# Late weights loaded one by one behind the DMA transposes, their splits moved, and the first transposes issued before the whole stack has landed

**Profile.** The page is one execution under the profiler, slowest core; times in us unless marked ns, Lnnn a source line. Parts: engine busy times, 40 slices in busy tenths (PEclk is TensorE's granted clock), DMA queues, the critical chain, the costliest instruction groups (busy, mean ns, idle before and its releaser), DMA issues.

```text
span 591.2 us, 11676 instructions; the slowest of 8 cores (587.1 to 591.2 us)
## 1 busy us (share of the span) xinstructions
PE 522.8 (88%) x4378; PEld 354.5 (60%) x4378; DVE 470.6 (80%) x900; ACT 428.0 (72%) x733; POOL 322.9 (55%) x222
## 2 busy tenths in 40 slices
PE   6974699999998798875999999989999789999994
PEld 4553466666667675454666676645675556666662
DVE  4892599999858997684988989756337879899987
ACT  4475499999836444686998989766626989999970
POOL 1051988888753894729676955026032358383431
PEclk8996699999999899987999999999999889999999
DMA  7979486757512340991231322100019775655442
GB/s 248 197 153 230 91 165 104 167 90 171 93 73 90 108 160 3 138 110 35 76 70 73 72 86 58 72 2 1 2 26 134 107 105 130 126 90 73 72 73 72
DMA packets 102535, 58.31 MB, mean 99 GB/s; under 512 B 86608, under 2 KB 93520, under 8 KB 102224
## 3 DMA queue, kind: packets, MB, share of 16 engines
q1 hardware_dynamic: 102480, 57.58, 47.2%
HBM read 26.10 MB, written 1.05 MB: 46 GB/s over the span
## 4 chain that ended last, share of the span: by engine, by line
PE 56%; DVE 16%; issue 8%; ACT 7%; DMA 7%; POOL 3%; SPq 3%; DVEq 0%; POOLq 0%; ACTq 0%
PE bank_tr L917 18%; PE bank_sc L500 11%; PE bank_sc L908 9%; PE bank_o L964 9%; PE bank_o L924 5%; DMA q_cat<-pt 4%; DVE probs L1336 4%; SPq L452 3%; ACT probs L1210 2%; PE bank_tr L1003 2%; DVE probs L1563 2%; DVE pt L1393 2%; DVE pt L600 2%; ACT pt L1174 1%; DVE pt L609 1%
## 5 line engine op out<-in xcount | busy, mean ns | idle before, releaser
L1336 DVE CUSTOM_DVE_ANT_0 probs<-bank_sc,ring_adj 128x1024 f32<-128x1024 f32 x168 | 203.2, 1216 | 5.0 <-PE bank_sc L908 4.8
L1210 ACT ACTIVATE probs<-probs,low_units 128x1024 f32<-128x1024 f32 x168 | 192.3, 1145 | 20.4 <-DVE low_units L1336 15.1
L917 PE MATMUL bank_tr<-ident,probs 128*128 128x128 f32 x1248 | 175.8, 284 | 23.1 <-ACT pt L1174 13.9
L917 PEld LDWEIGHTS bank_tr<-ident,probs 128*128 128x128 f32 x1248 | 145.9, 145 | 70.2 <-issue 20.0
L1393 DVE COPY pt<-bank_tr 128x512 f32<-128x512 f32 x152 | 104.5, 688 | 37.8 <-PE bank_tr L917 36.1
L908 PE MATMUL bank_sc<-k_cat,q_cat 96*128 96x512 f16 x384 | 115.3, 390 | 13.1 <-DVE low_units L1336 5.2
L1174 ACT ACTIVATE pt<-bank_tr 128x512 f32<-128x512 f32 x168 | 97.5, 586 | 23.4 <-PE bank_tr L917 22.7
L964 PE MATMUL bank_o<-pt,v_sb 128*32 128x256 f32 x1216 | 102.6, 390 | 0.8 <-ACT pt L1174 0.8
L924 PE MATMUL bank_o<-pt,v_parts 128*32 128x256 f16 x480 | 66.5, 278 | 12.1 <-DMA pt<-w_down 9.9
L924 PEld LDWEIGHTS bank_o<-pt,v_parts 128*32 128x32 f16 x480 | 41.1, 97 | 44.2 <-issue 39.1
L908 PEld LDWEIGHTS bank_sc<-k_cat,q_cat 96*128 96x128 f16 x384 | 35.2, 100 | 33.1 <-issue 14.0
(11 more groups left out here) (131 smaller groups left out, 835.9 us busy)
## 6 DMA issues: line engine op xcount, KB each, us to landing
ring_adj<-in_adj SPq DMA_DIRECT2D x32, 512.0 KB, 5.1
q_cat<-pt SPq DMA_DIRECT2D x36, 128.0 KB, 6.4
...
x_sb<-in_x_rows SPq DMA_DIRECT2D x1, 1024.0 KB, 12.0
...
```

Source lines behind the costliest of these rows:

```text
L917: last = pe.transpose(bank_tr[:, turn.bank((*key, i)), q * P:(q + 1) * P], src[:, (4 * i + q) * P:(4 * i + q + 1) * P], ident[:, :])
L1210: act.activation(probs_slot(a, s), probs_slot(a, s), ACT.Exp, scale=-1.0, bias=lift_slot(s) if by_dma(a, s) else low_slot(s), accum_out=su ...
L1336: dve.tensor_tensor_reduce(probs_slot(a, u), bank_sc[:, 2 * (u % 2):2 * (u % 2) + 2, :], ring_adj[:, tile % 4, :], -1.0, BIG, ALU.add, ALU ...
```

**Starting point.**

- time of 3 runs: 593.58 us median (592.87 to 594.0)
- time of the profiled execution: 593.08 us
- its span on the slowest core, core 1: 591.2 us
- spans of all eight cores: 587.1 to 591.2 us
- busy on core 1: TensorE, VectorE, ScalarE, GpSimd: 88%, 80%, 72%, 55%
- mean granted TensorE clock on core 1: 0.960

**Task.**

```python
# layer 0: attention with a bias from the adjacency
scores = Q K^T / sqrt(32) + (a_i + c_j + b_g + log(adj + 1e-9))
x = softmax(scores) V + x
# layer 1: graph attention, one head
logits = q_i + k_j + (1 - adj) * -1e9;  masked = leaky(logits)
x = softmax(masked) feat + x
# layer 2: attention on layernorm(x), gates from adj, Wo, then feed-forward
x = x + attended @ Wo + bo;  x = x + gelu(layernorm(x) @ Wf1 + bf1) @ Wf2 + bf2
# layer 3: attention with log(clip(adj)), Wo, layernorm
x = layernorm(x + out @ Wo + bo)
```

**Patch.** It has four parts.

1. **SP's order at the start.** The wait for the whole stack ahead of adjacency tile 2 is gone. `sp_turn_unit` waits for the stack only at unit 8, and no longer at unit 0: the transposes of units 0 and 4 write where the stack does not read. (In attention 1 no transpose belongs to unit 8.) Tile 3 is issued behind the transposes of unit 0, the rows of biases behind those of unit 16, the late chunks one or two at a time behind those of units 4, 8, 12 and on, and `w_o` in attention 1, behind unit 4. ScalarE's logarithms of tiles 2 and 3 move from steps 6 and 14 to steps 11 and 15.
2. **Where chunks are split.** The order is now `fc`, `up`, `down`, `qkv1`, `qkv2`. Nine are split inside attention 0 (two after each of the units 24 and 40), the three of `qkv1` right behind its last adjacency tile, and none in the graph stage.
3. **`qkv2`** is loaded after attention 1 and split in the feed-forward block; TensorE waits for the first twelve chunks before layer 2 and for all fifteen before layer 3.
4. **Homes.** `split_p` of attention 0 lies in `w_o_both` and the slot of units 4, 12, ... in `w_qkv1`, both of which are filled later now.

```diff
-LOGS_AT = [{6: 0, 14: 1, 22: 2, 30: 3, 38: 4, 46: 5}, {10: 0, 15: 1, 27: 2, 32: 3, 40: 4, 44: 5},
+LOGS_AT = [{11: 0, 15: 1, 22: 2, 30: 3, 38: 4, 46: 5}, {10: 0, 15: 1, 27: 2, 32: 3, 40: 4, 44: 5},
@@ sp_turn_unit
-        elif u % 8 == 0:
+        elif u == 0:
             sp.wait_ge(pe_turn, turn.filled((a, "V", V_PIECES - 1)))
+        elif u == 8:
             for g, dmas in enumerate(CAT_DMAS):
                 sp.wait_ge(cat_in[g], 16 * (a + 1) * dmas)
@@ block.sync
             sp_stack_rest(sp, 0)
-            for g, dmas in enumerate(CAT_DMAS):
-                sp.wait_ge(cat_in[g], 16 * dmas)
             sp_load_adj(sp, 2)
-            sp_load_adj(sp, 3)
-            sp.dma_start(rows[:, :, :], t["rows"][LATER_ROWS:].partition_broadcast(P)).then_inc(rows_in, 16)
-            for i in range(LATE_SLOTS):
-                sp_load_late(sp, i)
-            sp.dma_start(w_o_both[:, :, :, :], t["w_o"]).then_inc(w_o_in, 16)
...
+            LATE_BEHIND = {4: (0,), 8: (1, 2), 12: (3, 4), 20: (5,), 28: (6, 7), 36: (8,), 44: (9, 10), 52: (11,)}
             for u in range(0, UNITS, 4):
                 sp_turn_unit(sp, 0, u)
-                if u % 8 == 4 and u >= 12:
-                    sp_load_late(sp, LATE_SLOTS + (u - 12) // 8)
+                if u == 0:
+                    sp_load_adj(sp, 3)
+                for i in LATE_BEHIND.get(u, ()):
+                    sp_load_late(sp, i)
...
+            sp.wait_ge(pe_pv, pvs_before[1] + GROUPS)
+            sp.wait_ge(pe_turn, turn.filled((1, "R", GROUPS - 1)))
+            for i in range(LATE_ENDS["qkv1"], len(LATE)):
+                sp_load_late(sp, i)
             sp_stack_first(sp, 3)
@@ block.gpsimd
+            LATE_SPLIT = {2: (0,), 4: (1,), 6: (2, 3), 8: (4,), 10: (5, 6), 12: (7,), 14: (8,)}
             for n in range(2 * GROUPS):
                 split_unit(0, 4 * n)
...
-                if n % 2 == 0 and n >= 2:
-                    split_late(range(n // 2 - 1, n // 2))
+                split_late(LATE_SPLIT.get(n, ()))
...
+            split_late(range(LATE_ENDS["down"], LATE_ENDS["qkv1"]))
             residual(6)
...
             for i in range(NT + 3, 2 * NT):
                 bias(i)
-                split_late(range(i - NT + 4, i - NT + 5))
-            split_late(range(12, len(LATE)))
             reciprocal_std(0, 0, 4)
...
                 add_row(2 * h + 1, R_BF2)
+            split_late(range(LATE_ENDS["qkv1"], len(LATE)))
             clip(3 * NT + 2)
```

More of the change, by code:

```diff
@@ L246 @@
 CHUNK = DC * D
-LATE = ([("fc", 0)] + [("qkv1", i) for i in range(3)] + [("up", i) for i in range(4)] + [("down", i) for i in range(4)]
+LATE = ([("fc", 0)] + [("up", i) for i in range(4)] + [("down", i) for i in range(4)] + [("qkv1", i) for i in range(3)]
         + [("qkv2", i) for i in range(3)])
@@ L266, in graph_layers @@
     vec = sb("vec", [P, NCOLS])
-    w_qkv = [sb(f"w_qkv{a}", [P, 3, 2, DC, D], F16) for a in range(2)]
+    qkv_bytes = sb("w_qkv1", [P, 3 * DC * D])
+    w_qkv = [sb("w_qkv0", [P, 3, 2, DC, D], F16),
+             qkv_bytes[:, :].bitcast(F16).rearrange("p (i s c n) -> p i s c n", i=3, s=2, c=DC)]
     w_qkv.append(w_qkv[0])
@@ L278, in graph_layers @@
     w_up = sb("w_up", [P, 2, DC, F], F16)
-    down_bytes = sb("w_down", [P, 2 * N])
-    w_down = down_bytes[:, :].bitcast(F16).rearrange("p (s f n) -> p s f n", s=2, f=FC)
+    w_down = sb("w_down", [P, 2, FC, D], F16)
     rows = sb("rows", [P, len(ROW_SOURCES) - LATER_ROWS, D])
@@ L326, in graph_layers @@
     split_p = [home.bitcast(F16).rearrange("p (s n) -> p s n", s=2)
-               for home in (down_bytes[:, N:2 * N], late_bytes, late_bytes)]
+               for home in (w_o_both[:, :, :, :].rearrange("p a c n -> p (a c n)"), late_bytes, late_bytes)]
     pt_parts = flat.bitcast(F16).rearrange("p (b u s m q) -> p b u s m q", b=2, u=8, s=2, m=NT)
@@ L384, in probs_slot @@
         if u % 8 == 4:
-            return down_bytes[:, 0:N] if a == 0 else spare[:, :]
+            return qkv_bytes[:, 0:N] if a == 0 else spare[:, :]
         return probs[:, u % PROBS, :]
@@ L667, in pair_done @@
                     sp_load_adj(sp, STACK[a] * NT + 2 * q + 4 + i)
+            LATE_BEHIND = {4: (0,), 8: (1, 2), 12: (3, 4), 20: (5,), 28: (6, 7), 36: (8,), 44: (9, 10), 52: (11,)}
             for u in range(0, UNITS, 4):
                 sp_turn_unit(sp, 0, u)
-                if u % 8 == 4 and u >= 12:
-                    sp_load_late(sp, LATE_SLOTS + (u - 12) // 8)
+                if u == 0:
+                    sp_load_adj(sp, 3)
+                for i in LATE_BEHIND.get(u, ()):
+                    sp_load_late(sp, i)
                 if u % 16 == 12:
                     pair_done(0, u // 16)
-            for q, late in enumerate(((11,), (12, 13), (14,), ())):
+                if u == 16:
+                    sp.dma_start(rows[:, :, :], t["rows"][LATER_ROWS:].partition_broadcast(P)).then_inc(rows_in, 16)
+            for q in range(PAIRS):
                 sp.wait_ge(v_low, UNITS + 2 * (q + 1))
@@ L678, in _ @@
                     sp_load_adj(sp, NT + 2 * q + 4 + i)
-                for i in late:
-                    sp_load_late(sp, i)
             sp_stack_first(sp, 2)
@@ L685, in _ @@
                     sp_turn_unit(sp, 1, u)
+                if u == 4:
+                    sp.dma_start(w_o_both[:, :, :, :], t["w_o"]).then_inc(w_o_in, 16)
                 if u % 16 == 12:
                     pair_done(1, u // 16)
+            sp.wait_ge(pe_pv, pvs_before[1] + GROUPS)
+            sp.wait_ge(pe_turn, turn.filled((1, "R", GROUPS - 1)))
+            for i in range(LATE_ENDS["qkv1"], len(LATE)):
+                sp_load_late(sp, i)
             sp_stack_first(sp, 3)
@@ L717, in split_late @@
                     hi, lo = (late_part(name, k, part) for part in range(2))
-                    if i == LATE_ENDS["down"]:
+                    if i == LATE_ENDS["qkv1"]:
                         pool.wait_ge(pe_turn, turn.filled((0, "V", V_PIECES - 1)))
@@ L821, in _ @@
                     split_v(0)
-                if n in (1, 3):
-                    bias(2 + n // 2)
-                if n % 2 == 0 and n >= 2:
-                    split_late(range(n // 2 - 1, n // 2))
+                if n in (2, 3):
+                    bias(n)
+                split_late(LATE_SPLIT.get(n, ()))
                 if n % 2 and n >= 5:
@@ L1106, in _ @@
             pe.wait_ge(v_x, X_DONE[1] - 1)
-            pe.wait_ge(late_split, len(LATE))
+            pe.wait_ge(late_split, LATE_ENDS["qkv1"])
             pe_xT_there(pe, dense, 2, 0)
@@ L1145, in _ @@
             pe_xT_there(pe, dense, 3, 0)
+            pe.wait_ge(late_split, len(LATE))
             pe_qk(pe, dense, 2, (0, 1))
@@ L1688 @@
     qkv = [[chunked(by_dim(w_q)), chunked(by_dim(w_k)), chunked(w_v)] for w_q, w_k, w_v in of_layer]
-    late = {"fc": chunked(a["L1_gnn_fc_w"].T), "qkv1": np.stack(qkv[1], 1), "up": chunked(a["L2_gnn_Wf1"]),
-            "down": chunked(a["L2_gnn_Wf2"]), "qkv2": np.stack(qkv[2], 1)}
+    late = {"fc": chunked(a["L1_gnn_fc_w"].T), "up": chunked(a["L2_gnn_Wf1"]), "down": chunked(a["L2_gnn_Wf2"]),
+            "qkv1": np.stack(qkv[1], 1), "qkv2": np.stack(qkv[2], 1)}
     vectors = [(by_dim(a[source]) if name[:2] in ("bq", "bk") else a[source]).reshape(-1)[-n * P:]
```

**Estimate beforehand.** TensorE bounds attention 0 after a start stalled by late transposes; VectorE paces the graph stage. Core 1: 16.1 + 4.5 + 3.5 + 0.2 - 0.3 = 24.0, span 567.2; core 4's 568.4 plus 1.9 gives 570.3, forecast 570.5 us, range 564.5 to 581.0.

**After the run.** The edit saved 2.7% of the run time.

| | before | after |
|---|---|---|
| times of single executions | 592.87, 593.58, 594.0, 595.28 us | 575.27, 576.96, 576.99, 581.81 us |
| their median | 593.79 us | 576.98 us |
| ratio to before, 95% interval | | 0.9728 [0.9666, 0.9789] |
| profiled execution | 593.08 us | 576.96 us |
| its spans, slowest and mean of eight cores | 591.2 (core 1), 589.1 | 575.1 (core 5), 572.1 |

One more execution of the changed kernel, at 629.55 us, is left out: cores 4 to 7 ran at a granted clock of 0.81 to 0.85 in it.

The account below looks back on a forecast made before the run.

Parts of the forecast that it names:

- Attention 0's start: Units 8 to 17 of attention 0: earlier first transposes gain 16.1 us, bounds 14.0 and 17.1.
- The rival of the disturbed stack: Attention starts: queue not served in order, tile and transposes delay the stack; 581.4 us, chance 12%.
- The splits moved into attention 0: Attention 0's loop: two more chunks on GpSimd stay hidden under TensorE, cost 0; without that cover some 4 us.
- `qkv1` behind the loop: End of attention 0: three splits take 6 us and meet a GpSimd wait about as long; 0.3 us lost, at most 2.
- The graph stage: Graph stage: without chunk splits VectorE's small operations stretch less; gain 4.5 us, bounds 0 and 6.
- the rival "gives nothing": Graph stage: no gain, as tiles' GpSimd work meets VectorE instead or TensorE takes over; 575.0 us, chance 15%.
- Attention 1's start: Start of attention 1: first transpose issued behind the stack lands earlier; gain 3.5 us, bounds 0 and 5.
- Attention 2's start: Start of attention 2: same edit, but VectorE and ScalarE are the pace; gain 0.2 us, bounds 0 and 2.
- `qkv2` in the feed-forward block: Feed-forward block: the splits fit in GpSimd's idle 24.10 us, cost 0; with that cover gone up to 10 us.
- its own signs of being wrong: Whole kernel: stack landing later, VectorE waiting for a bias at unit 16 or 20, or the feed-forward block growing.
- the rival 2%, at 6 us: Feed-forward block: seven chunk instructions hold up VectorE's subtractions on TensorE's path, 6 us; 576.5 us, chance 2%.
- The slowest core changes: Whole span: core 4 gains 2.1 us less in attention 0 and becomes slowest, at 568.4 us.

Follow-up runs that it names:

- e3: Changed kernel with one chunk at a time split in attention 0's loop and two more behind it: units 17 to 40 at 46.21 us, mean span 577.2 us.
- e12: e9 with the chunks' loads later and apart: ratio to before 0.9629, median 572.81 us, units 17 to 40 at 41.99 us.
- e1: Changed kernel with the later rows' load moved behind attention 0's last unit: ratio to before 0.9701, units 17 to 40 at 42.97 us.
- e9: Changed kernel with rows loaded behind attention 0, `qkv2` split behind the feed-forward matmuls, logarithms back at units 6 and 14: ratio to before 0.9658.
- e6: Changed kernel with all three `qkv1` splits moved into the graph stage: end of attention 0 at 23.28 us, mean span 575.0 us.
- e2: Kernel before with attention 0's early start alone: ratio to before 0.9839, units 8 to 17 at 18.35 us.
- e11: e2 with the bias of tiles 2 and 3 behind the splits of units 8 and 12: units 8 to 17 at 16.39 us, mean span 576.3 us.
- e4: Changed kernel with the whole-stack wait put back in attentions 1 and 2: their units 8 to 17 at 24.85 and 18.40 us, mean span 577.4 us.
- e5: Changed kernel with the `qkv2` splits moved behind the feed-forward block's last matmuls: that stretch at 74.61 us, mean span 573.5 us.
- e10: e9 with one of the three `qkv1` splits moved into the graph stage: one execution, 571.85 us, mean span 567.8 us.
- e7: Changed kernel with the logarithms of tiles 2 and 3 back at units 6 and 14: units 8 to 17 at 15.86 us, mean span 570.5 us.

**Why the prediction was right in direction and 6.5 us too low.**

By its own steps, with core 1 where it gave a number for core 1. Its last addition is 0.3 off: 570.3 and the 0.5 between execution and median make 570.8, not 570.5.

- *Attention 0's start, 16.1*: 17.05 on core 1, at the upper bound (17.1); TensorE's and VectorE's waits of the earlier trace rows are gone and the nine units take 16.4, the floor of 16.3 that it had worked out from the earlier trace rows. The first transpose was issued 2.5 us ahead of the 35 that it named and landed 2.0 ahead of its 42.3. The rival of the disturbed stack fell: tile and transposes landed behind the stack, whose last copy came 10.7 us after unit 0's pass where it was 10.5 before. The Trainium skill, "DMA: Bandwidth & Descriptors", Queues, rings and completion order, says that each DMA engine takes the descriptors of a queue in the order of its ring; the 7.9 us of the first transpose behind the stack, and the 7.1 behind the rows, agree.
- *The splits moved into attention 0, 0*: **this step failed.** It counted GpSimd's room and not the queue. The doubled chunks cost nothing in units 17 to 40 (e3), as it said; but the loads that part 1 of the change puts between the transposes have no term in the sum at all: 1152 KB of rows behind unit 16 and two chunks each behind 8 and 12, ahead of transposes that TensorE awaits. Cost: 4.6 us on the mean, 3.4 on core 1. Over the kernels that share it, the stretch goes from 45.9 to 43.4 without the rows, to 42.0 with the chunks' loads apart (e12), against 41.0 before: 2.5 us for the rows (shown by e1), 1.4 for the chunks' loads (from e12 against e9, one execution of each, whose edit moves nothing else), and 1.0 that is open. The prediction had reckoned a megabyte at 4.5 us ahead of the first transpose and did not ask the same behind the fifth pair.
- *`qkv1` behind the loop, 0.3 lost, at most 2*: on core 1 0.7 won, on the mean 1.0 lost, on core 3 5.0. The assumption was that the splits meet a wait of GpSimd of their own length. They do where GpSimd is on time. On cores 3 and 5 a late transpose had eaten that wait, and they stood in front of the residuals (e6).
- *The graph stage, 4.5*: 3.3 on core 1 (3.03 within the eight passes, 0.24 behind). The mechanism holds, the size was off: in e2 and e11, with the chunks in the stage, it stays at 35.8 to 36.0. Its one-element operation (L1567 before, L1573 after) takes 0.16 in five of the eight passes:

```profile
172.04 0.87 DVE L1573 SCALAR_TENSOR_TENSOR small<-small 128x1 f32<-128x1 f32 x1
...
179.49 0.16 DVE L1573 SCALAR_TENSOR_TENSOR small<-small 128x1 f32<-128x1 f32 x1
...
183.27 0.87 DVE L1573 SCALAR_TENSOR_TENSOR small<-small 128x1 f32<-128x1 f32 x1
```

  The three others, at 0.87, start while GpSimd works on a tile (170.97 to 177.4, 182.8 to 189.4). The tiles' own work still stretches VectorE: the part of the rival "gives nothing" that was true. Taking every VectorE instruction on core 1 that is over 0.3 us above its shortest of the same form, 12 of them lost 9.0 us before, 5.3 beside a chunk and 3.7 beside a tile, against the prediction's 6 and 4; now 7 lose 5.4 us, 3.8 beside a tile and 1.7 beside the work that follows the tiles. The difference of 3.6 us is about the gain.
- *Attention 1's start, 3.5*: 4.9 on core 1, 3.1 on the mean; shown by e4.
- *Attention 2's start, 0.2*: 1.4 on core 1, 2.1 on the mean; 1.3 of it the wait (e4). It was said that VectorE and ScalarE are the pace there; the wait mattered as well. What won the rest is not shown.
- *`qkv2` in the feed-forward block, 0*: 1.4 lost (e5). This is one of its own signs of being wrong. It named the cover (VectorE half free) and gave the rival 2%, at 6 us. The cover takes most: VectorE's ten subtractions lose 2.9 us over what GpSimd's other work alone costs them (12.78 us against 9.92 in e5, where they stand as 6.69 for six, 1.85 for two and 0.69 each for two), and 1.4 reach TensorE. One of its reasons was misread: the two operations of 5.94 us are twice as wide as those of 2.49 that it set beside them, and the same L736 takes 2.76 us in attention 2 (at 490.26), so that only 0.4 of the 5.94 was stretch. The Trainium skill, "SBUF — State Buffer", Who interferes with whom, has VectorE with two SBUF inputs contend with a GpSimd instruction that reads SBUF, and with at most one SBUF input, outside its two-port modes, not. The rows agree on both sides: L602, L611 and L1573 stretch, the unit pass L1342, with `bank_sc` in PSUM, takes 1.21 to 1.23 us in every row of a timeline shown here. One SBUF input is not always safe, though: L1453, which adds a constant to one tile in SBUF, took 1.10 us beside a chunk and takes 0.17 now (as L1459, at 201.17). So nine chunks beside attention 0 leave its pass as it was, and three beside L611 cost 2.5 us.
- *The slowest core changes, 568.4 from core 4*: core 4 came to 569.6. But core 5 is the slowest, at 575.1: its attention 0 began 2.6 us later than before (these starts differ by core and execution, 26.8 to 29.2 us before and 27.5 to 29.4 now, and nothing shows that the change moved it), and it has the stop (3.7) and the late residual (3.1). The new stops hit cores unequally, so that the slowest is 3.0 above the mean, where it was 2.1 before. On core 1 the sum is right within 1.8 (22.2 for 24.0), by errors that cancel, which is luck: more won at the starts, 3.4 lost in the new stop.

Not settled: the last 1.0 us of units 17 to 40 in e12; the smaller stops at units 21 and 35 on some cores of the kernels with the rows late (up to 5.4 us at unit 21 in e1, 3.0 to 4.0 in e10); e7's stop at unit 13 on two cores; the rest of attention 2's gain; and what makes some cores' transposes of unit 56 late.
